# A two-layer decoder on one core: split context rows, tile-wise x loads, a new order in the experts' step

## Chip, core and metric

One core of a Trainium2 chip runs the whole program in one launch. The metric is the device time of that launch in microseconds (us), the median of the runs. All matrix products run on TensorE (PE); VectorE (DVE), ScalarE (ACT) and GpSimd (POOL) do the rest, and SyncE (SP) issues most of the DMAs.

## What is computed

x is [4, 512, 512] in float32: B = 4 sequences of S = 512 tokens, width D = 512, so T = 2048 token rows. Two decoder layers follow each other; each has attention, an attention over a context `ctx` [4, 512, 512], and a mixture of experts. The reference ends with these lines:

```python
x = x + _L0_attn_ref(_layernorm(x), Wq, Wk, Wv, Wo)          # 32 heads of 16, 8 kv heads, rope
x = x + _L0_xattn_ref(_layernorm(x), ctx, ctx, gamma)        # 8 heads, on the transposed view
x = x + _L0_ffn_ref(_layernorm(x), ...)                      # 8 experts of 352 units, top 2
x = x + _L1_attn_ref(_layernorm(x), w_qkv, w_proj, q_gain)   # 16 heads of 32, causal
x = x + _L1_xattn_ref(_layernorm(x), ctx, mask)              # below
x = x + _L1_ffn_ref(_layernorm(x), ...)                      # 16 experts of 256 units, top 2
```

The parts that the change touches most are the "memory" and the routed experts:

```python
def _L1_xattn_ref(hidden_states, memory_tokens, memory_mask):
    scores = jnp.einsum('bsd,bmd->bsm', hidden_states, memory_tokens) * scale
    scores = jnp.where(memory_mask[:, None, :], scores, neg_inf)
    attn = jax.nn.softmax(scores, axis=-1)
    readout = jnp.einsum('bsm,bmd->bsd', attn, memory_tokens)

for e in range(N_EXPERTS):                      # _L1_ffn_ref; combine is 0 but for the top 2
    h = jax.nn.silu(flat @ Wu[e]) * (flat @ Wg[e])
    out = out + combine[:, e:e + 1] * (h @ Wd[e])
```

## The kernel before

**Precision.** A float32 operand is split in two: `hi` is the value cast to the type fp32r, `lo` is the value minus `hi`. A product is made as three passes of PE (hi·hi, hi·lo, lo·hi). So nearly every operand needs a cast and a subtraction on some engine first.

**Phases.** The program is a row of phases with a barrier of all engines behind each: qkv0 (0 to 130 us), attn0 (130 to 580), proj0, cross0, ffn0route (957 to 1135), ffn0experts (1135 to 1455), ffn0shared (to 1588), qkv1 (from 1595), attn1, proj1, memory1 (2058 to 2208), ffn1route (2211 to 2353), ffn1experts (to 2645), ffn1shared (to 2738). Inside a phase each engine has its own program; semaphores tie them. A phase works on NT = 16 tiles of P = 128 token rows, NTB = 4 to a sequence. `pipeline` (line 67) and `unrolled` (line 81) run a step function for bases 0, 1, 2, ...; in the step of base s, stage j works on item s - j. `pipeline` makes a hardware loop of the middle, `unrolled` writes every step out.

**qkv, memory and route** start with the layer norm of x. `load_x` (line 121) brings one sequence, 4 tiles of rows, as one DMA with a semaphore of its own, and `tile_stats` (line 127) makes DVE wait for the sequence that a tile belongs to. In qkv (lines 233 on) SyncE issues the first sequence, ident and the weights, then the other sequences; in the route phase (lines 2443 on) the first sequence, the constants, and the rest.

**attn0** (paired attention, lines 880 to 1070) makes 16 units of work over NS = 4 buffers `k_st` and `q_st`. Each `k_st` has, besides the rows of k, two groups of rows that hold ones; in a later pass they add the running maximum (`attn_max_lo` and its fellows in `q_st`) to the scores. SyncE loads ident, waits for POOL's memset of `ones`, copies the ones into the four buffers by eight small DMAs (line 891), and then steps through the units, whose k and q it loads (line 904 on). PE waits ahead of its first product for ident, for the ones and for the filled parts of v. ACT first fills parts of v with ones. POOL has a side job, `context_split` (line 1568): for each sequence it loads the context's rows, splits them, and stores them to the DRAM arrays ctx_hi and ctx_lo, which cross0 reads.

**memory1** (lines 1996 to 2240) needs the context of each sequence twice: transposed (`kT_hi`, `kT_lo`, for the scores) and as rows (`m_hi`, `m_lo`, for the readout). SyncE loads ident and the mask, then x's first sequence, and then 16 raw halves of 0.5 MB, two of each kind to a sequence, through two buffers `raw`. POOL casts and subtracts each (32 operations); from the third half on SyncE waits for POOL to be done with a buffer. x's other sequences are issued behind the fourth half. PE's scores of a sequence wait for all four halves of it (`lo_made`).

**The expert phases** (lines 2757 to 3026). The route phase has sorted the 2T = 4096 pairs of token and expert into tiles of 128 rows that each belong to one expert, 40 tiles in layer 0 and 48 in layer 1 (`m.tiles`), and written a plan of the experts' numbers. Each tile is one step:
- SyncE loads the tile's row numbers, then the expert's up and gate weights `up_raw` (128 x 2816 floats in layer 0, 128 x 2048 in layer 1) and its down weights `dn_raw` (128 x 1536 and 128 x 1024), into two buffers each.
- POOL gathers the rows x (indirect DMA), then makes `dn_lo` = dn_raw - dn_hi (line 2883). Ahead of each gather it does a small addition on a tile `spare`.
- ACT, in this order: `hT_hi` (cast of the transposed h of the tile before, L2898), `up_hi` half 0 (L2890), `silu` (L2910), `xT_hi` (L2916), `up_hi` half 1, `dn_hi` (L2923), `y` (copy of the output).
- DVE, in this order: `hT_lo` (L3002), `up_lo` half 0 (L2994), `xT_lo` (L3013), `h` = up_ps x silu (L3020), `up_lo` half 1 (L2994).
- PE: the gate product (L2941), the up product, the transposes of x (L2967), those of h (L2951), and the down product of the tile before.

A step of base s works on tile s - 3 in the up halves and x's transposes, on s - 4 in gate, up, h and the down weights, on s - 5 in hT and y. The gate product of a tile needs both halves of its `up_hi` and `up_lo`.

## Time and profile before

| | us |
|---|---|
| median of 3 runs | 2746.02 |
| lowest and highest | 2740.64, 2747.05 |
| the profiled execution | 2739.86 |
| its span, from first to last instruction | 2738.3 |

| engine | busy us | share |
|---|---|---|
| PE | 2212.9 | 81% |
| DVE | 1751.6 | 64% |
| ACT | 1226.8 | 45% |
| POOL | 1206.9 | 44% |

The shares are means over phases with different limits; in the page's 40 slices PE's busy share goes from under 50% at the phases' starts to over 90% within them. The mean granted clock of TensorE is 0.904 of full speed. The times below are from one profiled execution, and a row's idle time names what ended it. A DMA's issue and its data's use are separate rows.

### The profile page before, as it was taken

How to read it: one execution, taken by the hardware profiler on the slowest of the kernel's cores; microseconds unless marked ns; L12 is line 12 of the kernel's file. 1: busy time of each engine (PE TensorE's matmuls, PEld its weight loads, DVE VectorE, ACT ScalarE, POOL GpSimd, SP SyncE). 2: the span in 40 equal slices, each digit the busy share in tenths (PEclk: the TensorE clock that was granted, in tenths of full speed). 3: DMA queues.
4: the chain of work that ended last, by engine and by line, in shares of the span. 5: the costliest groups of instructions: out<-in, count | busy, mean ns of one | idle time of the engine just before them, and what ended most of it. 6: DMA issues, size and time to landing. Idle time of an engine off the chain costs nothing. (4 is left out here: it accounts for less than half of the span.)

```text
span 2738.3 us, 41536 instructions
## 1 busy us (share of the span) xinstructions
PE 2212.9 (81%) x12096; PEld 1566.9 (57%) x12096; DVE 1751.6 (64%) x3169; ACT 1226.8 (45%) x1730; POOL 1206.9 (44%) x1152
## 2 busy tenths in 40 slices
PE   6678999956899649699997946699794959599979
PEld 5523333335556327588886935355373736488878
DVE  6458888826566474288885759566336665377755
ACT  2326777732433212288783224255431212388851
POOL 1235433332234346199994102122236134488862
PEclk9859999978899869899998979599897979799999
DMA  5552222137677352334335433444245142466555
GB/s 167 172 195 95 66 65 63 56 96 247 167 175 181 95 199 30 107 131 157 118 100 181 167 138 95 115 110 109 80 166 184 56 174 45 130 204 196 184 172 187
DMA packets 262184, 368.02 MB, mean 134 GB/s; under 512 B 61624, under 2 KB 142808, under 8 KB 258216
## 3 DMA queue, kind: packets, MB, share of 16 engines
q1 hardware_dynamic: 184232, 263.03, 30.8%
q0 software_dynamic: 35584, 82.46, 10.2%
q10 hardware_dynamic: 42240, 20.98, 2.6%
q8 instruction: 62, 1.02, 0.2%
q14 instruction: 66, 0.54, 0.1%
HBM read 365.03 MB, written 118.17 MB: 176 GB/s over the span
## 5 line engine op out<-in xcount | busy, mean ns | idle before, releaser
L1058 DVE TENSOR_REDUCE attn_neg_max<-attn_s_ps 128x1 f32<-128x512 f32 x512 | 323.0, 684 | 85.9 <-PE attn_s_ps L1002 85.7
L965 ACT ACTIVATE attn_probs<-attn_st_ps 128x1024 f32<-128x1024 f32 x256 | 254.4, 1024 | 147.4 <-PE attn_st_ps L983 146.3
L1002 PE MATMUL attn_s_ps<-attn_k_st,attn_q_st 48*128 48x512 f32 x512 | 207.1, 485 | 55.0 <-DMA attn_k_st<-kT_parts 33.7
L1002 PEld LDWEIGHTS attn_s_ps<-attn_k_st,attn_q_st 48*128 48x128 f32 x512 | 91.7, 198 | 223.7 <-DVE attn_neg_max L1058 175.4
L2994 DVE TENSOR_TENSOR ffn0experts_up_lo<-ffn0experts_up_raw,ffn0experts_up_hi 128x1408 fp32r<-128x1408 f32 x80 | 189.7, 2372 | 40.9 <-ACT ffn0experts_up_hi L2890 40.9
L2883 POOL TENSOR_TENSOR ffn0experts_dn_lo<-ffn0experts_dn_raw,ffn0experts_dn_hi 128x1536 fp32r<-128x1536 f32 x40 | 186.8, 4670 | 19.2 <-ACT ffn0experts_dn_hi L2923 17.3
L2994 DVE TENSOR_TENSOR ffn1experts_up_lo<-ffn1experts_up_raw,ffn1experts_up_hi 128x1024 fp32r<-128x1024 f32 x96 | 143.1, 1491 | 48.4 <-ACT ffn1experts_up_hi L2890 48.4
L1545 DVE CUSTOM_DVE_ANT_0 attn_masked<-attn_s_ps,attn_mask 128x512 f32<-128x512 f32 (+3 forms) x256 | 120.9, 490 | 80.4 <-PE attn_s_ps L1483 78.2
L432 POOL TENSOR_TENSOR qkv_q_cos<-qkv_qkv,qkv_cos 128x640 f32<-128x640 f32 x32 | 53.9, 1686 | 246.5 <-ACT qkv_qkv L378 246.5
L983 PE MATMUL attn_st_ps<-attn_q_st,attn_k_st 50*128 50x512 f32 x512 | 160.3, 458 | 2.1 <-DMA attn_q_st<-attn_max_lo 1.1
L2883 POOL TENSOR_TENSOR ffn1experts_dn_lo<-ffn1experts_dn_raw,ffn1experts_dn_hi 128x1024 fp32r<-128x1024 f32 x48 | 136.9, 2851 | 37.5 <-ACT ffn1experts_dn_hi L2923 37.5
L1453 ACT ACTIVATE attn_probs<-attn_st_ps 128x1024 f32<-128x1024 f32 (+3 forms) x128 | 89.7, 707 | 118.9 <-PE attn_st_ps L1470 118.0
L1021 PE MATMUL attn_o_ps<-attn_probs,attn_v 128*32 128x512 f32 x1024 | 141.3, 625 | 0.3
L1425 POOL TENSOR_SCALAR_AFFINE_SELECT attn_probs<-attn_probs 128x256 f32<-128x256 f32 x128 | 52.0, 406 | 173.3 <-ACT attn_probs L1453 173.1
L2890 ACT ACTIVATE ffn0experts_up_hi<-ffn0experts_up_raw 128x1408 fp32r<-128x1408 f32 x80 | 110.2, 1378 | 35.4 <-DMA ffn0experts_up_raw<-in_w_up 35.4
L1254 PE MATMUL cross_o_ps<-cross_probs,cross_v 128*128 128x512 f32 x256 | 120.3, 592 | 0.0
L2890 ACT ACTIVATE ffn1experts_up_hi<-ffn1experts_up_raw 128x1024 fp32r<-128x1024 f32 x96 | 101.5, 1057 | 41.0 <-DMA ffn1experts_up_raw<-in_w_up 40.9
L1483 PE MATMUL attn_s_ps<-attn_k_st,attn_q_st 96*128 96x512 f32 (+3 forms) x256 | 102.4, 410 | 19.2 <-DMA attn_v<-v 14.0
L1299 DVE TENSOR_REDUCE cross_neg_max<-cross_s_ps 128x1 f32<-128x512 f32 x128 | 82.2, 679 | 46.7 <-PE cross_s_ps L1238 46.5
L1206 ACT ACTIVATE cross_probs<-cross_st_ps 128x1024 f32<-128x1024 f32 x64 | 65.5, 1024 | 99.7 <-PE cross_st_ps L1223 99.7
L1483 PEld LDWEIGHTS attn_s_ps<-attn_k_st,attn_q_st 96*128 96x128 f32 x256 | 52.4, 206 | 85.1 <-DVE attn_top L1545 53.7
L919 POOL DMA_DIRECT2D attn_v<-v x32 | 25.4, 795 | 152.1 <-PE attn_o_ps L1021 99.0
(578 smaller groups left out, 6895.2 us busy)
## 6 DMA issues: line engine op xcount, KB each, us to landing
ffn0experts_up_raw<-in_w_up SPq DMA_DIRECT2D x40, 1408.0 KB
ffn1experts_up_raw<-in_w_up SPq DMA_DIRECT2D x48, 1024.0 KB
ffn0experts_dn_raw<-in_w_down SPq DMA_DIRECT2D x40, 768.0 KB
ffn1experts_dn_raw<-in_w_down SPq DMA_DIRECT2D x48, 512.0 KB
qT_parts<-qkv_qT_hi ACTq DMA_DIRECT2D x48, 256.0 KB
attn_q_st<-qT_parts SPq DMA_DIRECT2D x128, 96.0 KB
attn_q_st<-qT_parts SPq DMA_DIRECT2D x48, 256.0 KB, 3.7
ffn_y<-ffn1experts_y SPq DMA_DIRECT2D x48, 256.0 KB, 3.1
```

The source lines that it names most:

```text
L965: act.activation(probs[g][:, :, :], st_ps[g % 2][:, :, :], ACT.Exp, scale=scale).then_inc(exp_ready, 1)
L983: mm = pe.matmul(st_ps[g % 2][:, r, :], k_st[p][half, kc * P:(kc + 1) * P], q_st[p][half, hp, :], start=True, stop=True)
L1002: pe.matmul(s1_ps[BANK[g]][:, :], q_st[p][half, hp, qt * P:(qt + 1) * P], k_st[p][half, :], start=True, stop=True).then_inc(s1_ready, 1)
L1021: mm = pe.matmul(o_ps[32 * h:32 * h + 32, :], v[p][:, kc, :], probs[2 * kc + h // 2][:, h % 2, :], start=kc == 0, stop=kc == KC - 1)
L1058: dve.tensor_reduce(neg_max[p % 2][:, col:col + 1], s1_ps[BANK[g]][:, :], AX.X, ALU.max, negate=True).then_inc(s1_read, 1)
L1254: mm = pe.matmul(o_ps[:, :], v[p][:, kc, :], probs[2 * st.slot(stage, 2) + g][:, b, :], start=kc == 0, stop=kc == KC - 1)
L1453: act.activation(probs[g][:, :, q0:S], st_ps[g % 2][:, :, q0:S], ACT.Exp, scale=scale).then_inc(exp_ready, 1)
L1483: pe.matmul(s1_ps[at % 2][:, 0:keys], q_st[p][0:ROWS, h, qt * P:(qt + 1) * P], k_st[p][0:ROWS, 0:keys], start=True, stop=True).then_inc(s1 ...
L1545: dve.tensor_tensor_reduce(masked[k % 2][:, 0:keys], s1_ps[place(t, n) % 2][:, 0:keys], mask[:, S - keys:S], 1.0, 3.0 * NEG, ALU.add, ALU. ...
L2883: pool.tensor_tensor(dn_lo[p][:, :, :], dn_raw[p][:, :, :], dn_hi[p][:, :, :].bitcast(F32), ALU.subtract).then_inc(dn_lo_ready, 1)
L2890: act.activation(hi[:, chunks, :], raw[:, chunks, :], ACT.Copy).then_inc(up_hi_ready, 1)
L2994: dve.tensor_tensor(lo[:, chunks, :], raw[:, chunks, :], hi[:, chunks, :].bitcast(F32), ALU.subtract).then_inc(up_lo_ready, 1)
```

## The change

- **x.** The first sequence of x that qkv, memory and route read comes as four DMAs of one tile each, with a semaphore per tile (`load_first_x`, `x_semaphores`).
- **attn0.** SyncE starts with the first unit's loads; ident comes behind them, in the step of base 1. The eight DMAs of ones move to ACT's queue. PE's waits for ones, ident and v's fills stand where each is first used.
- **memory1.** `m_hi` and `m_lo` are loaded from ctx_hi and ctx_lo, which attn0's side job wrote; only the transposed context is loaded raw, in 8 halves, and split by POOL (16 operations in place of 32). x's first sequence is issued ahead of ident and the mask, the others ahead of the first wait for POOL. PE waits for `m_in` ahead of the readout, and its steps are written out.
- **Experts.** One tile less: 39 and 47. POOL's additions on `spare` go, and its steps are written out. ACT makes `up_hi` half 0 first, then `y` (one step later than before, at stage 6), then `hT_hi`; DVE makes `up_lo` half 0 ahead of `hT_lo`. The scratch y has 128 rows less.

The diff, without most of its context lines:

```diff
@@ -118,15 +118,27 @@
         self.nc.all_engine_barrier()
+def x_semaphores(sem, first):
+    shared = [sem(f"x_loaded{b}") for b in range(B)]
+    return [sem(f"x_loaded_tile{t}") if t // NTB == first else shared[t // NTB] for t in range(NT)]
...
     for b in batches:
-        e.dma_start(x[:, NTB * b:NTB * (b + 1), :], x_in[b * S:(b + 1) * S, :].rearrange("(c p) d -> p c d", p=P)).then_inc(x_loaded[b], 16)
+        e.dma_start(x[:, NTB * b:NTB * (b + 1), :], x_in[b * S:(b + 1) * S, :].rearrange("(c p) d -> p c d", p=P)).then_inc(x_loaded[NTB * b], 16)
+def load_first_x(e, x, x_in, x_loaded, b):
+    for t in range(NTB * b, NTB * (b + 1)):
+        e.dma_start(x[:, t, :], x_in[t * P:(t + 1) * P, :]).then_inc(x_loaded[t], 16)
 def tile_stats(dve, n, t, x, x_loaded, stats, mean_var, ln_step):
-    dve.wait_ge(x_loaded[t // NTB], 16)
+    dve.wait_ge(x_loaded[t], 16)
@@ -202,7 +214,7 @@
         w_lo_ready = sem("w_lo_ready")
-        x_loaded = [sem(f"x_loaded{b}") for b in range(B)]
+        x_loaded = x_semaphores(sem, 0)
@@ -232,7 +244,7 @@
         def _(sp):
-            load_x(sp, x, x_in, x_loaded, (0,))
+            load_first_x(sp, x, x_in, x_loaded, 0)
@@ -884,13 +896,9 @@
         def _(sp):
-            sp.dma_start(ident[:, :], ident_dram).then_inc(consts_in, 16)
-            sp.wait_ge(ones_set, 1)
-            for p in range(NS):
-                for r in range(2):
-                    sp.dma_start(k_st[p][64 * r + ROWS:64 * r + TOP, :].bitcast(F32), ones[0:2, :]).then_inc(ones_in, 16)
-            def step(st):
+            def step(st):
+                if st.turn is None and st.base == 1:
+                    sp.dma_start(ident[:, :], ident_dram).then_inc(consts_in, 16)
@@ -944,6 +952,9 @@
             for p in range(NS):
+                for r in range(2):
+                    act.dma_start(k_st[p][64 * r + ROWS:64 * r + TOP, :].bitcast(F32), ones[0:2, :]).then_inc(ones_in, 16)
+            for p in range(NS):
@@ -967,12 +978,10 @@
         def _(pe):
-            pe.wait_ge(consts_in, 16)
-            pe.wait_ge(ones_in, 16 * 2 * NS)
-            pe.wait_ge(filled, NS)
...
                 t, p = st.item(3), st.slot(3)
+                if st.first(3) and g == 0:
+                    pe.wait_ge(ones_in, 16 * 2 * NS)
@@ -1004,6 +1013,8 @@
                 t, p = st.item(2), st.slot(2)
+                if st.first(2):
+                    pe.wait_ge(consts_in, 16)
@@ -1015,6 +1026,8 @@
                     pe.wait_ge(v_in[p], 16 * st.uses(stage))
+                    if st.first(stage):
+                        pe.wait_ge(filled, NS)
@@ -1993,7 +2006,8 @@
     return prepare
-def memory_phase(nc, name, x_in, x_out, ctxT_raw, ctx_rows, mask_u8, ident_dram):
+def memory_phase(nc, name, x_in, x_out, ctxT_raw, ctx_split, mask_u8, ident_dram):
@@ -2038,7 +2052,8 @@
         lo_made = sem("lo_made")
-        x_loaded = [sem(f"x_loaded{b}") for b in range(B)]
+        x_loaded = x_semaphores(sem, 0)
+        m_in = [sem(f"m_in{b}") for b in range(B)]
@@ -2063,20 +2078,19 @@
         def _(sp):
+            load_first_x(sp, x, x_in, x_loaded, 0)
...
             sp.dma_start(mask[:, :, :], mask_u8).then_inc(consts_in, 16)
-            load_x(sp, x, x_in, x_loaded, (0,))
-            for n in range(4 * B):
-                if n >= 2:
-                    sp.wait_ge(hi_made, n - 1)
-                    sp.wait_ge(lo_made, n - 1)
-                b, half = n // 4, slice(n % 2 * KD // 2, (n % 2 + 1) * KD // 2)
-                src = ctxT_raw[b] if n // 2 % 2 == 0 else ctx_rows[b * S:(b + 1) * S, :].rearrange("(c p) d -> p c d", p=P)
-                sp.dma_start(raw[n % 2][:, :, :], src[:, half, :]).then_inc(raw_in[n % 2], 16)
-                if n == 3:
+            for b in range(B):
+                for n in range(2 * b, 2 * b + 2):
+                    if n >= 2:
+                        sp.wait_ge(hi_made, n - 1)
+                        sp.wait_ge(lo_made, n - 1)
+                    sp.dma_start(raw[n % 2][:, :, :], ctxT_raw[b][:, n % 2 * KD // 2:(n % 2 + 1) * KD // 2, :]).then_inc(raw_in[n % 2], 16)
+                if b == 0:
                     load_x(sp, x, x_in, x_loaded, (1, 2, 3))
+                for dst, src in zip((m_hi, m_lo), ctx_split):
+                    sp.dma_start(dst[:, b, :, :].bitcast(F32), src[b * S:(b + 1) * S, :].rearrange("(c p) d -> p c d", p=P)).then_inc(m_in[b], 16)
@@ -2088,12 +2102,12 @@
         def piece(n, which):
-            return ((kT_hi, kT_lo), (m_hi, m_lo))[n // 2 % 2][which][:, n // 4, n % 2 * KD // 2:(n % 2 + 1) * KD // 2, :]
+            return (kT_hi, kT_lo)[which][:, n // 2, n % 2 * KD // 2:(n % 2 + 1) * KD // 2, :]
...
             pool.memset(ones_raw[:, :], 1.0).then_inc(ones_set, 1)
-            for n in range(4 * B):
+            for n in range(2 * B):
@@ -2144,7 +2158,7 @@
                     pe.wait_ge(xT_lo_ready, t + 1)
-                    pe.wait_ge(lo_made, t // NTB * 4 + 4)
+                    pe.wait_ge(lo_made, t // NTB * 2 + 2)
@@ -2165,6 +2179,7 @@
                     pe.wait_ge(pT_lo_ready, t + 1)
+                    pe.wait_ge(m_in[t // NTB], 32)
@@ -2173,7 +2188,7 @@
                     mm.then_inc(y_ready, 1)
-            pipeline(pe, NT, 4, step)
+            unrolled(pe, NT, 4, step)
@@ -2365,7 +2380,8 @@
         filled = sem("filled")
-        x_loaded = [sem(f"x_loaded{g}") for g in range(TG)]
+        order = [tile_of(NTB * g) // NTB for g in range(TG)]
+        x_loaded = x_semaphores(sem, order[0])
@@ -2442,8 +2458,7 @@
         def _(sp):
-            order = [tile_of(NTB * g) // NTB for g in range(TG)]
-            load_x(sp, x, x_in, x_loaded, order[0:1])
+            load_first_x(sp, x, x_in, x_loaded, order[0])
@@ -2765,11 +2780,13 @@
     ph = Phase(nc, name)
-    U, UC, NTL, NE = m.units, m.chunks, m.tiles, m.routed
+    U, UC, NE = m.units, m.chunks, m.routed
+    NTL = 2 * T // P + NE - 1
+    HALF = m.tiles // 2
...
         ident = sb("ident", [P, P])
-        plan = sb("plan", [1, NTL, 2], I32)
+        plan = sb("plan", [1, m.tiles, 2], I32)
@@ -2785,7 +2802,6 @@
         y = [sb(f"y{p}", [P, D]) for p in range(2)]
-        spare = sb("spare", [P, 2])
@@ -2794,7 +2810,6 @@
         pads_set = sem("pads_set")
-        spare_step = sem("spare_step")
@@ -2830,7 +2845,7 @@
             def tile_of(st, stage):
-                return st.item(stage) // 2 + st.slot(stage, 2) * (NTL // 2)
+                return st.item(stage) // 2 + st.slot(stage, 2) * HALF
@@ -2858,22 +2873,16 @@
             for p in range(2):
-                sp.wait_ge(stored[p], 16 * (NTL // 2))
+                sp.wait_ge(stored[p], 16 * ((NTL + 1 - p) // 2))
...
         def _(pool):
-            pool.memset(spare[:, :], 0.0).then_inc(spare_step, 1)
-            pool.wait_ge(spare_step, 1)
...
                         pool.wait_ge(x_ps_ready, t - 3)
-                    pool.wait_ge(spare_step, t + 1)
-                    pool.tensor_tensor(spare[:, 1:2], spare[:, 0:1], spare[:, 0:1], ALU.add).then_inc(spare_step, 1)
@@ -2881,7 +2890,7 @@
                     pool.tensor_tensor(dn_lo[p][:, :, :], dn_raw[p][:, :, :], dn_hi[p][:, :, :].bitcast(F32), ALU.subtract).then_inc(dn_lo_ready, 1)
-            pipeline(pool, NTL, DEPTH, step, 4)
+            unrolled(pool, NTL, DEPTH, step, 4)
@@ -2890,18 +2899,24 @@
             def step(st):
+                if st.live(3):
+                    t, p = st.item(3), st.slot(3, 2)
+                    act.wait_ge(up_in[p], 16 * st.uses(3, 2))
+                    if st.reused(3, 2):
+                        act.wait_ge(up_ready, t - 1)
+                    split_half(0, up_hi[p], up_raw[p])
+                if st.live(6):
+                    t, p = st.item(6), st.slot(6, 2)
+                    act.wait_ge(down_ready, t + 1)
+                    if st.reused(6, 2):
+                        act.wait_ge(stored[p], 16 * (st.uses(6, 2) - 1))
+                    act.activation(y[p][:, :], y_ps[p][:, :], ACT.Copy).then_inc(y_ready, 1)
...
                     act.activation(hT_hi[p][:, :, :], h_ps[:, :, :], ACT.Copy).then_inc(hT_hi_ready, 1)
-                if st.live(3):
-                    t, p = st.item(3), st.slot(3, 2)
-                    act.wait_ge(up_in[p], 16 * st.uses(3, 2))
-                    if st.reused(3, 2):
-                        act.wait_ge(up_ready, t - 1)
-                    split_half(0, up_hi[p], up_raw[p])
@@ -2921,12 +2936,6 @@
                     act.activation(dn_hi[p][:, :, :], dn_raw[p][:, :, :], ACT.Copy).then_inc(dn_hi_ready, 1)
-                if st.live(5):
-                    t, p = st.item(5), st.slot(5, 2)
-                    act.wait_ge(down_ready, t + 1)
-                    if st.reused(5, 2):
-                        act.wait_ge(stored[p], 16 * (st.uses(5, 2) - 1))
-                    act.activation(y[p][:, :], y_ps[p][:, :], ACT.Copy).then_inc(y_ready, 1)
@@ -2994,17 +3003,17 @@
             def step(st):
+                if st.live(3):
+                    t, p = st.item(3), st.slot(3, 2)
+                    if st.reused(3, 2):
+                        dve.wait_ge(up_ready, t - 1)
+                    split_half(0, t, up_lo[p], up_raw[p], up_hi[p])
...
                     dve.tensor_tensor(hT_lo[p][:, :, :], h_ps[:, :, :], hT_hi[p][:, :, :].bitcast(F32), ALU.subtract).then_inc(hT_lo_ready, 1)
-                if st.live(3):
-                    t, p = st.item(3), st.slot(3, 2)
-                    if st.reused(3, 2):
-                        dve.wait_ge(up_ready, t - 1)
-                    split_half(0, t, up_lo[p], up_raw[p], up_hi[p])
@@ -3324,7 +3333,7 @@
     x_early = scratch("x_early", [EARLY * P, D])
-    y = scratch("y", [m.slots, D])
+    y = scratch("y", [m.slots - P, D])
@@ -3370,7 +3379,7 @@
     out_proj_phase(nc, "proj1", attnT, w_proj1, x3, x4, True, True, sums=sums, inverses=inverses, spread_dram=head_spread0)
-    memory_phase(nc, "memory1", x4, x5, ctx_chunks, ctx_rows, ctx_mask, ident)
+    memory_phase(nc, "memory1", x4, x5, ctx_chunks, ctx_split, ctx_mask, ident)
```

## Rows read from the trace of the kernel before

**Rows 1.** Instructions of the tiles x_ps: ns min/median/max, then first and last start, us.
```profile
L2967 PE MATMUL ffn0experts_x_ps<-ffn0experts_ident,ffn0experts_x x160: 270/272/446, 1147.9 to 1438.3; 128*128 128x128 f32 x160
...
L2967 PE MATMUL ffn1experts_x_ps<-ffn1experts_ident,ffn1experts_x x192: 270/273/444, 2371.2 to 2632.3; 128*128 128x128 f32 x192
```

**Rows 2.** Timeline, one step of ffn0experts: start us, duration us, engine, line, tiles [idle before <-releaser].
```profile
1293.67 4.73 POOL L2883 TENSOR_TENSOR ffn0experts_dn_lo<-ffn0experts_dn_raw,ffn0experts_dn_hi 128x1536 fp32r<-128x1536 f32 x1
...
1295.09 0.43 PE L2941 MATMUL ffn0experts_gate_ps<-ffn0experts_up_hi,ffn0experts_xT_hi 128*128 128x352 f32 x1 [0.46 <-DVE ffn0experts_up_lo L2994]
...
1295.36 0.56 DVE L3002 TENSOR_TENSOR ffn0experts_hT_lo<-ffn0experts_h_ps,ffn0experts_hT_hi 128x384 fp32r<-128x384 f32 x1 [0.32 <-ACT ffn0experts_hT_hi L2898]
...
1296.63 3.25 DVE L2994 TENSOR_TENSOR ffn0experts_up_lo<-ffn0experts_up_raw,ffn0experts_up_hi 128x1408 fp32r<-128x1408 f32 x1 [0.72 <-ACT ffn0experts_up_hi L2890]
...
1299.53 1.48 ACT L2923 ACTIVATE ffn0experts_dn_hi<-ffn0experts_dn_raw 128x1536 fp32r<-128x1536 f32 x1
...
1300.84 1.61 DVE L2994 TENSOR_TENSOR ffn0experts_up_lo<-ffn0experts_up_raw,ffn0experts_up_hi 128x1408 fp32r<-128x1408 f32 x1
...
1301.09 4.72 POOL L2883 TENSOR_TENSOR ffn0experts_dn_lo<-ffn0experts_dn_raw,ffn0experts_dn_hi 128x1536 fp32r<-128x1536 f32 x1
...
1301.57 0.49 PE L2951 MATMUL ffn0experts_h_ps<-ffn0experts_ident,ffn0experts_h 128*128 128x128 f32 x3
```

**Rows 3.** Timeline of POOL and DVE in qkv0 and in qkv1.
```profile
53.68 1.55 POOL L432 TENSOR_TENSOR qkv_q_cos<-qkv_qkv,qkv_cos 128x640 f32<-128x640 f32 x1 [4.07 <-ACT qkv_qkv L378]
...
53.90 1.36 DVE L140 TENSOR_SCALAR qkv_var_eps<-qkv_mean_var 128x4 f32<-128x4 f32 x1
...
1696.66 0.83 DVE L320 TENSOR_TENSOR qkv_q_rot<-qkv_q_cos,qkv_head_scale 128x640 f32<-128x640 f32 x1
...
1696.85 2.03 POOL L432 TENSOR_TENSOR qkv_q_cos<-qkv_qkv,qkv_cos 128x640 f32<-128x640 f32 x1 [4.97 <-ACT qkv_qkv L378]
...
1697.40 1.76 DVE L330 TENSOR_SCALAR qkv_xn<-qkv_x,qkv_mean_var,qkv_rstd 128x512 f32<-128x512 f32 x1
```

**Rows 4.** Windows in ffn1route: stretch, us, busy of PE, PEld, DVE, ACT, POOL, PEclk, DMA, GB/s.
```profile
2332.60:2335.40 2.80, 0.00 (x1) 0.00 (x1) 1.38 (x2) 1.23 (x2) 1.98 (x3) 0.97 0.13 10
2335.40:2338.80 3.40, 3.40 (x8) 2.74 (x9) 0.00 (x0) 0.00 (x0) 2.79 (x3) 0.52 0.08 5
```

**Rows 5.** Timeline, steps of ffn1experts.
```profile
2502.75 1.21 DVE L2994 TENSOR_TENSOR ffn1experts_up_lo<-ffn1experts_up_raw,ffn1experts_up_hi 128x1024 fp32r<-128x1024 f32 x1
...
2503.36 2.85 POOL L2883 TENSOR_TENSOR ffn1experts_dn_lo<-ffn1experts_dn_raw,ffn1experts_dn_hi 128x1024 fp32r<-128x1024 f32 x1 [0.30 <-ACT ffn1experts_dn_hi L2923]
...
2504.01 0.39 PE L2941 MATMUL ffn1experts_gate_ps<-ffn1experts_up_hi,ffn1experts_xT_hi 128*128 128x256 f32 x1 [0.23 <-DVE ffn1experts_up_lo L2994]
...
2504.51 0.42 DVE L3002 TENSOR_TENSOR ffn1experts_hT_lo<-ffn1experts_h_ps,ffn1experts_hT_hi 128x256 fp32r<-128x256 f32 x1 [0.55 <-ACT ffn1experts_hT_hi L2898]
...
2508.76 2.86 POOL L2883 TENSOR_TENSOR ffn1experts_dn_lo<-ffn1experts_dn_raw,ffn1experts_dn_hi 128x1024 fp32r<-128x1024 f32 x1 [0.29 <-ACT ffn1experts_dn_hi L2923]
```

**Rows 6.** Timeline of attn0's start, SyncE's queue and PE.
```profile
130.96 5.07 SPq L891 DMA_DIRECT2D attn_k_st<-attn_ones  x8
...
136.07 1.57 SPq L904 DMA_DIRECT2D attn_q_st<-qT_parts  x2
...
147.95 1.19 PE L1002 MATMUL attn_s_ps<-attn_k_st,attn_q_st 48*128 48x512 f32 x3 [24.94 <-DMA attn_k_st<-kT_parts]
...
163.39 1.22 PE L1002 MATMUL attn_s_ps<-attn_k_st,attn_q_st 48*128 48x512 f32 x3 [5.55 <-DMA attn_k_st<-kT_parts]
```

**Rows 7.** Timeline of DVE at the start of memory1.
```profile
2061.26 0.21 DVE L2182 CAST memory_ones<-memory_ones_raw 1x128 fp32r<-1x128 f32 x1 [6.36 <-DMA memory_mask<-in_ctx_mask]
...
2080.09 0.69 DVE L132 BATCH_NORM_STATS2 memory_stats<-memory_x 128x6 f32<-128x512 f32 x1 [9.13 <-DMA memory_x<-x]
```

**Rows 8.** Timeline of DVE at the start of qkv0 and of ffn1route.
```profile
13.46 0.69 DVE L132 BATCH_NORM_STATS2 qkv_stats<-qkv_x 128x6 f32<-128x512 f32 x1 [2.05 <-DMA qkv_x<-in_x]
...
2222.42 0.70 DVE L2615 CAST ffn1route_r_hi<-ffn1route_r_raw 128x64 fp32r<-128x64 f32 x1 [1.71 <-DMA ffn1route_r_bias<-in_bias]
```

## The prediction

> **What bounds the kernel now.** I read the page's time slices first, then the timeline at the head of each phase that the diff touches, then the waits of the two expert phases, and last single steps of these. The phases run one after another behind barriers, so a microsecond counts only where it shortens a phase. Two sorts of places matter: the ramps, where TensorE (PE) is idle until the first data have come, and the expert phases, which repeat one step.
>
> The expert phases are the longest regular stretch. From the first to the last transposition of x, ffn0experts takes 39 steps in 290.4 us (7.45 each) and ffn1experts 47 in 261.1 us (5.56 each) [rows 1]. What sets the 7.41 us of a regular step is neither PE nor VectorE (DVE) nor GpSimd (POOL) alone, but a thing that DVE and POOL hold in turn [rows 2]. POOL's dn_lo starts at 1293.67 and ends at 1298.40. DVE's first half of up_lo (L2994, "lower half 0" below) starts at 1296.63 and takes 3.25 us, though the second half, of the same shape, takes 1.61 at 1300.84: it ends 1.48 us after dn_lo did. The next dn_lo starts at 1301.09 while the second half runs until 1302.45, and ends at 1305.81, 3.36 us after it. So subtractions with two SBUF operands exclude each other: 3.36 (dn_lo) + 1.48 (half 0) + 0.96 (from its end at 1299.88 to 1300.84, xT_lo and h, which take their first operand from PSUM and were not slowed) + 1.61 (half 1) = 7.41. That is the period. PE waits 0.46 us per step for half 1 and needs 6.97 by itself (from the gate product at 1295.09 to the end of the h transposes at 1302.06).
>
> **The expert phases after the change.** One step less is run in each: 38 and 46 intervals, worth 7.45 and 5.56 us. ScalarE (ACT) now makes upper half 0 ahead of y and hT_hi, and DVE makes lower half 0 ahead of hT_lo. ACT's later operations stay where they are: silu waits for the gate product, so dn_hi still ends at 1301.01, 5.92 us after the gate product began, and dn_lo still asks at +6.00 (1301.09). The removed spare addition on POOL and its unrolled loop cost or save nothing while dn_lo waits for dn_hi anyway; what hid them is that wait. What does move is DVE: hT_lo lay before half 0, in time that POOL used anyway. It now lies between half 0 and half 1, where nobody holds the shared resource. Its 0.56 us, less 0.08 of overlap as between neighbours on DVE (0.09 in [rows 3]: 1697.49 against 1697.40), push half 1 back by 0.48. Today half 1 asks 0.25 us before dn_lo (1300.84 against 1301.09). After the change it would ask 0.23 us after it.
>
> Who asks first matters for a whole instruction. In qkv0, POOL started at 53.68 and a 4-column DVE operation at 53.90 took 1.36: it ended at 55.26, just after POOL's end at 55.23. A lead of 0.22 was enough for POOL. And a waiting POOL is served before DVE's next operation: at 1696.66 to 1697.49 DVE multiplied, POOL asked at 1696.85, and DVE's next one (1697.40) took 1.76 us, until 1699.16: only after POOL's end at 1698.88 did it go on [rows 3]. So a step goes like this, from its gate product:
>
> long step: dn_lo is granted at 6.00 and holds until 9.4; half 1 ends at 10.95; the next gate product starts then, and PE has idled some 4 us (10.95 less its 6.97).
>
> After such a gap the clock falls. At 2332.6 PE idled 2.8 us; in the next 3.4 us the granted clock was 0.52 [rows 4]. So 3.4 us of work at 1.2 instead of 2.4 GHz, 1.7 us lost per long step.
>
> short step: DVE had run ahead, asks for half 1 right after h, before dn_hi is done, and PE sets the time: 6.97 + 1.7 = 8.67.
>
> third step: dn_lo was granted 0.35 before the step began and is released at +3.0; half 0, hT_lo, xT_lo and h bring the request for half 1 to 3.0 + 2.92 = 5.95, against 6.00 for dn_lo: near a tie. If DVE gets it, the step takes 7.6 and the one after it is long again (request at 6.2 against 6.0); if POOL does, this one is long.
>
> The mean is (10.95 + 8.67 + 7.6) / 3 = 9.07, or (10.95 + 8.67) / 2 = 9.81 with the tie lost; without the fall of the clock it would be 8.5. I take 9.07, since a lead on paper of 0.05 is still a lead: 38 x 9.07 = 344.7, that is +54 us, with bounds of +33 (8.5) and +82 (9.81).
>
> In ffn1experts the lead of half 1 is larger: 2502.75 against 2503.36, 0.61 us [rows 5]. hT_lo there is 0.42 us, 0.34 net, so DVE still asks first by 0.27 and the order holds; the step grows by that: 5.40 (from dn_lo to dn_lo, 2503.36 to 2508.76) + 0.34, with dn_lo's later start taken as 0.04, gives 5.78. 46 x 5.78 = 265.9. Today 47 x 5.40 is 253.8, 7.3 under the 261.1: some five steps are about 1.5 us longer, as a weight load comes late. In these half 1 will come after dn_hi, and each becomes a long step: dn_lo granted 4.75 after the gate product (2504.01 to 2508.76 [rows 5]), 2.25 of holding (2.85 less the 0.60 it waited for half 1), 1.21 for half 1 and 0.04, in all 8.25; then one of PE's 5.17 (5.40 less its wait of 0.23), plus 1.7 for the clock. The pair takes 3.56 us more than two regular steps: five times that, +18. Sum 283.9 against 261.1: +23 us. Bounds: +9 if none of them flips and half of the 7.3 stays, +87 if all steps do (below).
>
> **The ramps.** Attention's first unit: SyncE's queue (SPq) issues the eight rows of ones from 130.96 for 5.07 us, then the first unit's q at 136.07; PE starts at 147.95 [rows 6]. The eight DMAs move to ACT's queue, where 5.1 us lie ahead of the fills of v and the table load, whose results are wanted only after the first unit's scores; the identity moves behind the first unit (one more issue of SPq out of the way). The loads start 5.7 us earlier, but meet the context load of POOL's side job, so I count 5 for the first unit. The second unit (163.39) had to share with that job's stores and would now be mostly in before them: up to 10. What is late next is the third and fourth unit's load, which pass through the same DMA engines as the side job: I take 7, between 3 and 12. The three waits of PE move behind work and cost nothing.
>
> Memory: DVE reaches the second batch's rows at 2070.95 and waits 9.13 us, until 2080.09 [rows 7]. These rows are now issued before any wait on POOL, and land some 10 us earlier. But the mask, for which DVE waits until 2061.26, now comes behind 1 MB of x, for which I count about 3 us of the 9.13. That leaves 6, plus about 1 for fewer POOL splits in DVE's way. POOL's eight splits less save nothing further, as PE is busy throughout in the phase's second half. The two loads per batch of split rows add 4 MB in all, half a phase ahead of need. I take 7, between 4 and 10. Unrolling PE's code there is put at nothing (PE had no gap at the loop's end), within 2 us either way.
>
> First tiles row by row in qkv0, qkv1 and both routes: their first batch's statistics come earlier, but the next thing DVE needs is late anyway: in qkv0 the second batch of x, at 13.46 after a wait of 2.05, in ffn1route the constants, at 2222.42 after a wait of 1.71 [rows 8]; qkv1 and ffn0route repeat the pattern. Three more issues of SyncE come ahead of those; the queue holds enough bytes to cover them. Zero, between -1 and +1 each.
>
> **Sum.** +54 + 23 - 7 - 7 = +63 us. The profiled execution took 2739.9 (span 2738.3 and 1.6 around it); the median of the runs is 2746.0, 0.2% above it. Forecast: 2809.
>
> **Rivals.**
>
> The order holds (half 1 before dn_lo) in ffn0experts too, because the race is lost by POOL: for it speaks how small 0.23 us is. Then steps are 7.41 + 0.48 = 7.89: 38 x 7.89 = 299.8 (+9), and ffn1experts +9: with the ramps +4, 2750. The decision falls where dn_lo asks later than half 1, +6.48 from the gate product.
>
> The Trainium skill, SBUF — State Buffer, "SBUF: two separate sides", says that the shared port pair is an exclusive lock held for a whole instruction by whoever starts first, and that a DMA issued on GpSimd cannot write its descriptors while DVE holds it. By the first half the long steps come; by the second the gather, no longer kept behind half 0 by the spare addition, might end late enough for dn_lo to ask after half 1, which is this rival's 2750.
>
> The change helps: DVE and ACT run ahead and PE sets the step, 6.97 and 5.17. 38 x 6.97 = 264.9 (-26) and 46 x 5.17 = 237.8 (-23), with the ramps -63: 2677. It needs lower half 0 to be served before dn_lo; but dn_hi ends before ACT has even started upper half 0 of the next tile, so POOL waits already. This speaks against it.
>
> Worse: ffn1experts flips in every step, from a lead of 0.27 lost to a few late semaphores: (8.25 + 5.17 + 1.7) / 2 = 7.56, 46 x 7.56 = 347.8 (+87) in place of +23: 2873.
>
> The change doesn't bring the ramps (another load holds the data back): forecast + 14, 2823, inside the forecast's own range.
>
> **How the numbers follow.** Forecast 0.55 (own range 2780 to 2845), order holds 0.15, helps 0.15, worse 0.10, and 0.05 for what I don't see. The range reaches over all but the helping case and the unseen: 2722 to 2875. A measurement of this kernel tells 0.3% (8 us) from no change. Faster 0.20 (the helping case, and the order held with good ramps), within 0.3% 0.10, slower 0.70.
>
> **What would show it.** In the profile after: in ffn0experts dn_lo starting before half 1, half 1 about 4.9 us long in every second or third step, steps of 11 and 9 in turn, a granted clock well under 0.99 there; in ffn1experts steps of 5.8. First score product of attention at about 143, of memory some 6 us sooner after its phase's start. Wrong would be equal steps under 7.4 with half 0 at 1.6 us: then the shared resource is not handed out as I read it. Equal steps of 7.9 would mean that only the race went the other way.

## The result, and the profile after

The changed kernel takes 2848.5 us (2845.31 to 2859.04, 4 runs) beside 2743.3 us for the kernel before in the same session. The ratio is 1.0392, 95% interval 1.0357 to 1.0427: 3.9% slower, 105 us. The forecast was 2809, with a range of 2722 to 2875.

The head of the page after, with the granted clock of its 40 slices:

```profile
span 2849.1 us, 40816 instructions
...
PE 2272.9 (80%) x12020; PEld 1612.9 (57%) x12020; DVE 1837.8 (65%) x3159; ACT 1212.6 (43%) x1716; POOL 1127.0 (40%) x1042
...
PEclk9868999978999589788888887779987979799999
```

The span grew by 110.8 us. PE is busy for 60 us more although its list is 76 products shorter: the products ran at a lower clock. DVE is busy for 86 us more with a shorter list, since its operations wait for the shared resource while they count as busy. POOL's busy time fell by 80 us: the additions on `spare` (107.5) and half of memory's splits (27.5) are gone, and dn_lo of ffn0experts is busy for 29 less, since less of it is such waiting; the gathers on the other hand are busy for 74 more, and dn_lo of ffn1experts for 10 more. In ffn0experts (slices 17 to 22) PEclk reads 788888, where the page before has 899998.

Where the time lies can be read from `silu`, of which each step of the expert phases has one. Before, then after (ns min/median/max, first and last start in us):

```profile
L2910 ACT ACTIVATE ffn0experts_silu<-ffn0experts_gate_ps x40: 463/464/467, 1156.5 to 1445.6; 128x352 f32<-128x352 f32 x40
...
L2910 ACT ACTIVATE ffn1experts_silu<-ffn1experts_gate_ps x48: 362/384/385, 2378.2 to 2637.6; 128x256 f32<-128x256 f32 x48
```

```profile
L2925 ACT ACTIVATE ffn0experts_silu<-ffn0experts_gate_ps x39: 463/463/465, 1162.1 to 1549.0; 128x352 f32<-128x352 f32 x39
...
L2925 ACT ACTIVATE ffn1experts_silu<-ffn1experts_gate_ps x47: 383/384/387, 2484.4 to 2750.2; 128x256 f32<-128x256 f32 x47
```

ffn0experts went from 289.1 us (39 intervals of 7.41) to 386.9 us (38 of 10.18): +97.8. ffn1experts went from 259.4 us to 265.8 (46 of 5.78): +6.4. Everything else together makes +6.6 in this pair of executions.

A timeline of ffn0experts after (start us, duration us), one long step from gate product to gate product; these rows answer to [rows 2]:

```profile
1307.10 1.61 DVE L3003 TENSOR_TENSOR ffn0experts_up_lo<-ffn0experts_up_raw,ffn0experts_up_hi 128x1408 fp32r<-128x1408 f32 x1
...
1307.40 4.67 POOL L2892 TENSOR_TENSOR ffn0experts_dn_lo<-ffn0experts_dn_raw,ffn0experts_dn_hi 128x1536 fp32r<-128x1536 f32 x1 [7.32 <-ACT ffn0experts_dn_hi L2938]
...
1308.63 4.92 DVE L3003 TENSOR_TENSOR ffn0experts_up_lo<-ffn0experts_up_raw,ffn0experts_up_hi 128x1408 fp32r<-128x1408 f32 x1
...
1308.77 0.42 PE L2950 MATMUL ffn0experts_gate_ps<-ffn0experts_up_hi,ffn0experts_xT_hi 128*128 128x352 f32 x1
...
1312.23 2.16 POOL L2886 DMA_INDIRECT ffn0experts_x<-ffn_xn,ffn0experts_idx  x1 [0.16 <-issue]
...
1313.19 1.48 ACT L2938 ACTIVATE ffn0experts_dn_hi<-ffn0experts_dn_raw 128x1536 fp32r<-128x1536 f32 x1
...
1313.48 0.54 DVE L3016 TENSOR_TENSOR ffn0experts_hT_lo<-ffn0experts_h_ps,ffn0experts_hT_hi 128x384 fp32r<-128x384 f32 x1
...
1314.55 0.51 DVE L3029 TENSOR_TENSOR ffn0experts_h<-ffn0experts_up_ps,ffn0experts_silu 128x352 f32<-128x352 f32 x1
...
1314.75 3.48 POOL L2892 TENSOR_TENSOR ffn0experts_dn_lo<-ffn0experts_dn_raw,ffn0experts_dn_hi 128x1536 fp32r<-128x1536 f32 x1 [0.36 <-ACT ffn0experts_dn_hi L2938]
...
1314.98 4.73 DVE L3003 TENSOR_TENSOR ffn0experts_up_lo<-ffn0experts_up_raw,ffn0experts_up_hi 128x1408 fp32r<-128x1408 f32 x1
...
1318.37 2.17 POOL L2886 DMA_INDIRECT ffn0experts_x<-ffn_xn,ffn0experts_idx  x1
...
1319.76 0.66 PE L2950 MATMUL ffn0experts_gate_ps<-ffn0experts_up_hi,ffn0experts_xT_hi 128*128 128x352 f32 x1 [2.92 <-DVE ffn0experts_up_lo L3003]
```

From 1308.77 to 1319.76 the long step takes 10.99 us. POOL's dn_lo of 1307.40 holds the shared resource to 1312.07, half 0 (1308.63) needs 4.92 us for that reason, hT_lo, xT_lo and h follow, and half 1 asks at 1314.98. But dn_lo has asked at 1314.75, 0.23 us sooner, and half 1 ends only at 1319.71, just ahead of the gate product. In a short step half 1 asks first (in the one before, at 1307.10, against 1307.40 for dn_lo). So the distances from silu to silu alternate without exception from the second pair on: 12.7, 7.8, 12.7, 7.8. A pair takes 20.5 us either way; from gate product to gate product it is 10.99 and some 9.5, since the products at the lower clock lie between the gate product and silu.

Windows of the changed kernel: the gap ahead of that gate product, three stretches behind it, and the phase (columns as in [rows 4]):

```profile
1316.70:1319.70 3.00, 0.14 (x2) 0.00 (x0) 3.00 (x2) 0.91 (x2) 2.86 (x2) 0.86 0.00 0
1319.70:1325.00 5.30, 5.24 (x19) 5.17 (x20) 2.01 (x3) 0.92 (x2) 0.84 (x1) 0.50 0.77 246
1325.00:1326.00 1.00, 1.00 (x6) 1.00 (x5) 0.69 (x1) 1.00 (x2) 0.00 (x0) 0.64 0.87 357
1326.00:1327.00 1.00, 1.00 (x8) 1.00 (x7) 0.00 (x0) 1.00 (x2) 0.00 (x0) 1.00 0.83 300
1170.00:1530.00 360.00, 292.47 (x1399) 265.66 (x1398) 277.16 (x177) 207.94 (x246) 217.81 (x70) 0.83 0.29 95
```

Behind a gap of 3 us PE's clock was granted at 0.50, the lower of its two levels, for some 6 us: all of the first 5.3, about 0.7 of the microsecond behind them (its mean is 0.64), and then no more.

### The profile page after: what moved, and what is told of

The parts are those of the page before. It is cut to its first block and busy times, and to the rows that moved or that the text cites. A ratio compares the mean times of both kernels' runs of the same rounds, so it can differ in the third digit from the quotient of the medians.

```text
span 2849.1 us, 40816 instructions
## 1 busy us (share of the span) xinstructions
PE 2272.9 (80%) x12020; PEld 1612.9 (57%) x12020; DVE 1837.8 (65%) x3159; ACT 1212.6 (43%) x1716; POOL 1127.0 (40%) x1042
## 5 line engine op out<-in xcount | busy, mean ns | idle before, releaser
L3003 DVE TENSOR_TENSOR ffn0experts_up_lo<-ffn0experts_up_raw,ffn0experts_up_hi 128x1408 fp32r<-128x1408 f32 x78 | 244.5, 3168 | 15.2 <-ACT ffn0experts_up_hi L2899 15.1
L2892 POOL TENSOR_TENSOR ffn0experts_dn_lo<-ffn0experts_dn_raw,ffn0experts_dn_hi 128x1536 fp32r<-128x1536 f32 x39 | 157.8, 4045 | 158.9 <-ACT ffn0experts_dn_hi L2938 158.9
L3003 DVE TENSOR_TENSOR ffn1experts_up_lo<-ffn1experts_up_raw,ffn1experts_up_hi 128x1024 fp32r<-128x1024 f32 x94 | 193.7, 2067 | 37.3 <-ACT ffn1experts_up_hi L2899 37.0
L2892 POOL TENSOR_TENSOR ffn1experts_dn_lo<-ffn1experts_dn_raw,ffn1experts_dn_hi 128x1024 fp32r<-128x1024 f32 x47 | 146.7, 3121 | 46.9 <-ACT ffn1experts_dn_hi L2938 46.9
L2950 PE MATMUL ffn0experts_gate_ps<-ffn0experts_up_hi,ffn0experts_xT_hi 128*128 128x352 f32 x156 | 68.6, 440 | 61.6 <-DVE ffn0experts_up_lo L3003 45.4
L2886 POOL DMA_INDIRECT ffn0experts_x<-ffn_xn,ffn0experts_idx x39 | 80.4, 2061 | 53.8 <-DMA ffn0experts_idx<-ffn_token_of_slot 47.9
```

Of the source, the lines that this page charges most:

```text
L2892: pool.tensor_tensor(dn_lo[p][:, :, :], dn_raw[p][:, :, :], dn_hi[p][:, :, :].bitcast(F32), ALU.subtract).then_inc(dn_lo_ready, 1)
L3003: dve.tensor_tensor(lo[:, chunks, :], raw[:, chunks, :], hi[:, chunks, :].bitcast(F32), ALU.subtract).then_inc(up_lo_ready, 1)
```

## The experiments

All ratios are against the kernel before, run on the same chip; the 95% interval stands behind them.

**1. The old order back, all else changed.** In the changed kernel the ACT and DVE blocks of the experts' step (the hunks at lines 2890, 2921 and 2994 of the diff) go back; shortened to the order:

```diff
 # ACT
-split_half(0), y (stage 6), hT_hi, silu, xT_hi, split_half(1), dn_hi
+hT_hi, split_half(0), silu, xT_hi, split_half(1), dn_hi, y (stage 5)
 # DVE
-split_half(0), hT_lo, xT_lo, h, split_half(1)
+hT_lo, split_half(0), xT_lo, h, split_half(1)
```

> The changed kernel with the order of ACT's and DVE's operations in the experts' step put back; all other parts of the change stay. Theory (the new order loses the race for the resource that DVE and POOL hold in turn, and nothing else costs much): steps of 7.41 and 5.40 us again in the expert phases, one fewer in each, so -13 us for these; memory -3, attention between -5 and +7. In all 2725 to 2745. Rival (the unrolled POOL, the missing spare addition or the other parts cost the time): steps over 8 us in ffn0experts, 2800 or more.

Measured: 2726.0 us, ratio 0.9918 (0.9894 to 0.9941). The steps are 7.41 and 5.40 us again, one fewer in each phase. So all of the loss comes from the order, and what is left of the change is a gain of 0.8% (one tile less in each phase is worth 7.4 + 5.4 us of it, memory about 5). The rival (unrolled POOL, the missing spare addition) is out.

**2. The new order alone**, in the kernel before: the same edit the other way round, with + and - exchanged, and no other hunk of the diff.

> The kernel before with the new order of ACT's and DVE's operations alone; 40 and 48 tiles, and the spare addition on POOL stays. Theory: ffn0experts alternates between steps of 12.7 and 7.8 us, ffn1experts takes 5.73 us a step: +110 and +15, in all about 2865. Rival (the spare addition matters, for without it POOL's gather is not held back): ffn0experts stays at 7.9 us a step or less, about 2770.

Measured: 2857.3 us, ratio 1.0407 (1.0362 to 1.0452). With the spare addition in place the steps alternate too, so that addition neither protects nor harms. Nor does the gather (L2886) decide. In the changed kernel it runs from 1312.23 to 1314.39 (the POOL rows of the timeline above), is over before dn_hi is (1314.67), and dn_lo waits for dn_hi. This run gives one thing more. Among its first eight pairs five are of about 11.0 and 6.8 us, mixed with longer ones (11.8 and 7.5, say); from the twentieth step on all are 12.7 and 7.8. Windows over the first two pairs and a late one, from silu to silu, show what differs, the granted clock (the column behind POOL):

```profile
1169.17:1187.02 17.85, 14.13 (x82) 12.66 (x81) 15.26 (x11) 11.73 (x15) 13.83 (x7) 1.00 0.22 62
1187.02:1206.36 19.34, 15.61 (x82) 14.09 (x81) 15.57 (x11) 11.87 (x15) 14.14 (x7) 0.91 0.44 155
1335.80:1356.40 20.60, 16.91 (x82) 15.28 (x81) 15.73 (x11) 11.87 (x14) 14.43 (x7) 0.83 0.43 148
```

The first pair, 11.00 and 6.85, is 17.85 us at full clock, a late one 20.5: the fall of the clock costs 2.65 us a pair. The rest is 3.0 (17.85 against 2 x 7.41 = 14.82). Of this, 0.9 is hT_lo's own time in the chain, as the steps of 7.87 in experiment 3 show (2 x 0.46), and the remaining 2.1 the lost turn.

**3. A delay added.** In the changed kernel ACT's copy y moves from behind upper half 0 to directly ahead of dn_hi:

```diff
                 split_half(0, up_hi[p], up_raw[p])
-                ... y (L2913)
...
                 split_half(1, up_hi[p], up_raw[p])
+                ... y
                 ... dn_hi (L2938)
```

> The changed kernel with one operation of ACT moved: the copy y (0.60 us, some 0.5 in the chain) stands directly ahead of dn_hi instead of behind upper half 0. It delays dn_hi, and so POOL's request, by some 0.5 us, and does nothing for any other engine. Theory (who asks first keeps the resource for a whole instruction): half 1 now asks at 6.48 and dn_lo at about 6.5 or later from the gate product, so in most steps half 1 goes first; ffn0experts comes to 7.9 us a step, and the kernel to about 2760, 85 us faster for a delay added. Rival (the time goes by how much work lies on the engines, or dn_hi is on a chain to PE): no faster than 2848, or some us slower.

Measured: 2755.5 us, ratio 1.0034 (1.0012 to 1.0056); that is 93 us faster than the changed kernel. The timeline of this kernel shows the cause:

```profile
1299.82 0.43 PE L2950 MATMUL ffn0experts_gate_ps<-ffn0experts_up_hi,ffn0experts_xT_hi 128*128 128x352 f32 x1
...
1304.26 0.59 ACT L2932 ACTIVATE ffn0experts_y<-ffn0experts_y_ps 128x512 f32<-128x512 f32 x1
...
1304.73 1.49 ACT L2938 ACTIVATE ffn0experts_dn_hi<-ffn0experts_dn_raw 128x1536 fp32r<-128x1536 f32 x1
...
1306.03 1.61 DVE L3003 TENSOR_TENSOR ffn0experts_up_lo<-ffn0experts_up_raw,ffn0experts_up_hi 128x1408 fp32r<-128x1408 f32 x1
...
1306.30 4.70 POOL L2892 TENSOR_TENSOR ffn0experts_dn_lo<-ffn0experts_dn_raw,ffn0experts_dn_hi 128x1536 fp32r<-128x1536 f32 x1 [0.85 <-ACT ffn0experts_dn_hi L2938]
```

dn_hi ends at 1306.22, dn_lo asks at 1306.30, and half 1 has asked at 1306.03. From the gate product (1299.82) half 1 asks at +6.21, just as in the changed kernel, and dn_lo at +6.48 in place of +5.98: only dn_lo has moved. Half 1 has the lead, the steps are 7.87 us each from the fourth on, and the clock stays up (columns as above):

```profile
1170.00:1450.00 280.00, 251.72 (x1408) 221.85 (x1407) 275.12 (x177) 208.00 (x246) 236.42 (x70) 0.99 0.38 121
```

Half a microsecond more on ACT takes 93 us from the kernel. This is the run that tells the race from every account in which work or chain length sets the time.

**4. DVE's order or ACT's.** In the changed kernel the ACT part of the edit of experiment 1 alone (first run), and its DVE part alone (second run).

> The changed kernel with ACT's old order (hT_hi, upper half 0, ..., y last) and DVE's new one (lower half 0 ahead of hT_lo). Theory: it is DVE's order that puts hT_lo between the two halves and so loses the race; ACT's order has no share. ffn0experts alternates as in the changed kernel: 2840 to 2860. Rival (ACT's order, with upper half 0 and y ahead of hT_hi, is what delays half 1): about 2730.

> The changed kernel with DVE's old order (hT_lo ahead of lower half 0) and ACT's new one (upper half 0, y, hT_hi). Theory: steps of 7.41 and 5.40 us, as half 0 waits for POOL's release in any case: 2715 to 2740. Rival: hT_hi, now behind upper half 0 and y, delays hT_lo and with it everything on DVE, and the steps are 8 us or more: over 2760.

Measured: with DVE's new order alone 2848.6 us, ratio 1.0388 (1.0362 to 1.0413), steps of 12.7 and 7.8 but for the first five; with ACT's new order alone 2727.0, ratio 0.9940 (0.9919 to 0.9962), steps of 7.41. The whole loss is the place of hT_lo (0.54 us) on DVE.

**5. dn_hi early.** If half 1 can't be kept ahead of dn_lo, dn_lo can be put where DVE doesn't need the resource. In the changed kernel ACT makes dn_hi directly behind upper half 0:

```diff
                 split_half(0, up_hi[p], up_raw[p])
+                ... dn_hi
                 ... y
                 ... hT_hi
                 ... silu
                 ... xT_hi, split_half(1)
-                ... dn_hi
```

> The changed kernel with one operation of ACT moved: dn_hi stands directly behind upper half 0, ahead of y and hT_hi, and doesn't wait behind silu. Then dn_lo asks while DVE makes lower half 0, is granted right behind it and holds the resource while DVE makes hT_lo, xT_lo and h, which don't need it; half 1 comes next. Theory: 1.61 + 3.4 + 1.61 = 6.6 us of holding, under PE's own 6.97, so PE sets the step: 7.0 in ffn0experts, 5.2 in ffn1experts, in all about 2700. Rival (ACT becomes the bound, or silu behind dn_hi delays h): steps of 7.5 to 8, 2740 to 2770.

Measured: 2725.1 us, ratio 0.9932 (0.9913 to 0.9952): 123 us faster than the changed kernel, but 25 short of what the theory gave. The regular steps are 6.76 us (forecast 7.0) and 5.28 (forecast 5.2). Between them stand steps of 7.9 to 8.8 and of 6.3 to 7.3 us. What ended ACT's waits (us in total, times, longest) in ffn0experts and in ffn1experts tells why:

```profile
ACT ffn0experts_up_hi L2899 <- DMA ffn0experts_up_raw<-in_w_up: 21.5, 8, 3.0
...
ACT ffn1experts_up_hi L2899 <- DMA ffn1experts_up_raw<-in_w_up: 66.9, 17, 35.9
```

A new expert's weights are now late (in ffn1experts one wait, of 35.9, is the phase's start). The faster step has laid bare the weight loads. So this order by itself is no faster than the old one: experiment 1 took 2726.0 us. From first to last silu it has 271.2 us against 281.1 in ffn0experts, but 259.3 against 253.9 in ffn1experts.

**6. The loads in halves.** On top of 5, the up and gate weights come in two DMAs, each issued as soon as its half of the buffer is free (ACT waits for each half on a semaphore of its own):

```diff
-                    if st.reused(2, 2):
-                        sp.wait_ge(up_lo_ready, 2 * t - 2)
-                    sp.dma_start(up_raw[p][:, :, :], ..., cond=new).then_inc(up_in[p], 16)
+                    for h in range(2):
+                        if st.reused(2, 2):
+                            sp.wait_ge(up_lo_ready, 2 * t - 3 + h)
+                        part = slice(h * KD // 2, (h + 1) * KD // 2)
+                        sp.dma_start(up_raw[p][:, part, :], ..., cond=new).then_inc(up_in[p][h], 16)
```

> The kernel with dn_hi early, with the up and gate weights loaded in two DMAs, one per half, each with a semaphore of its own; the first one is issued as soon as half 0 of the buffer's last tile has been subtracted. In the profile of dn_hi_early ACT waited 21.5 us for these loads in ffn0experts (8 times) and 31 us beyond the first in ffn1experts (17 times), at the tiles where the expert changes, and each such step is 1.3 to 2 us longer than the rest. Theory (the load of a new expert's weights is the next bound): most of these steps come down to 6.8 and 5.3 us, 2690 to 2705. Rival (the load is bound by its bytes, and twice the DMAs only cost issue time): 2720 to 2735.

Measured: 2701.9 us, ratio 0.9819 (0.9782 to 0.9856). This is the fastest version, 1.8% under the kernel before and 5% under the changed one. ACT's waits for the loads, in the same two stretches:

```profile
ACT ffn0experts_up_hi L2901 <- DMA ffn0experts_up_raw<-in_w_up: 34.3, 2, 32.0
...
ACT ffn1experts_up_hi L2901 <- DMA ffn1experts_up_raw<-in_w_up: 41.9, 7, 32.9
```

In ffn0experts two waits are left, one of them the phase's start (32.0); in ffn1experts 7 of the 17, again with the start (32.9). The loads in halves were not run with the old order, so how the 24 us under experiment 1 divide between order and loads is not shown. A timeline of ffn0experts in this kernel shows the order that works:

```profile
1304.40 1.49 ACT L2915 ACTIVATE ffn0experts_dn_hi<-ffn0experts_dn_raw 128x1536 fp32r<-128x1536 f32 x1 [0.78 <-PE ffn0experts_y_ps L2992]
...
1305.97 3.54 POOL L2894 TENSOR_TENSOR ffn0experts_dn_lo<-ffn0experts_dn_raw,ffn0experts_dn_hi 128x1536 fp32r<-128x1536 f32 x1 [2.30 <-ACT ffn0experts_dn_hi L2915]
...
1306.79 0.56 DVE L3019 TENSOR_TENSOR ffn0experts_hT_lo<-ffn0experts_h_ps,ffn0experts_hT_hi 128x384 fp32r<-128x384 f32 x1 [0.89 <-ACT ffn0experts_hT_hi L2927]
...
1307.73 0.69 DVE L3025 TENSOR_TENSOR ffn0experts_xT_lo<-ffn0experts_x_ps,ffn0experts_xT_hi 128x512 fp32r<-128x512 f32 x1 [0.38 <-ACT ffn0experts_xT_hi L2939]
```

dn_hi ends at 1305.89, dn_lo runs from 1305.97 to 1309.51 without being slowed much (3.54 us; the shortest of this kernel is 3.47), and meanwhile DVE makes hT_lo and xT_lo, which take their first operand from PSUM, in their usual 0.56 and 0.69 us.

**7. Attention alone**, in the kernel before; of the diff only the hunks at lines 884 to 1015:

```diff
-            sp.dma_start(ident[:, :], ident_dram).then_inc(consts_in, 16)
...
-                    sp.dma_start(k_st[p]..., ones[0:2, :]).then_inc(ones_in, 16)
...
+                    act.dma_start(k_st[p]..., ones[0:2, :]).then_inc(ones_in, 16)
```

> The kernel before with attn0's part of the change alone: the rows of ones on ACT's queue, the first unit's loads first, ident behind them, PE's waits at their first use. The forecast of the prediction: 3 to 12 us faster, 7 most likely. Rival, from the profile of the changed kernel: PE waits 4 us less for data at the start, but it runs the same work while its clock still stands at 0.50, and attention as a whole ends no earlier: within 3 us of before.

Measured: 2744.4 us, ratio 0.9996 (0.9979 to 1.0012). That is the rival; the interval, from 6 us faster to 3 slower, leaves out the 7 of the forecast. PE does wait less for its data: first the kernel before, then this one (us in total, times, longest):

```profile
PE attn_s_ps L1002 <- DMA attn_k_st<-kT_parts: 33.7, 4, 24.9
```

```profile
PE attn_s_ps L999 <- DMA attn_k_st<-kT_parts: 28.0, 4, 23.3
```

The first product of the first and of the second unit, in this kernel (before: 147.95 and 163.39 [rows 6]):

```profile
145.56 1.22 PE L999 MATMUL attn_s_ps<-attn_k_st,attn_q_st 48*128 48x512 f32 x3 [23.33 <-DMA attn_k_st<-kT_parts]
...
155.97 1.30 PE L999 MATMUL attn_s_ps<-attn_k_st,attn_q_st 48*128 48x512 f32 x3 [0.50 <-DVE attn_neg_max L1059]
```

The phase's first DMA is issued at 129.73 here and at 130.41 before. Counted from it, the first unit starts 1.7 us earlier (15.8 in place of 17.5), the second 6.7 (26.2 in place of 33.0).

This shows in the work done by 190 us (first row of each; PE 32.74 us busy before, 39.24 now). Windows of before, of this kernel, and of the one of experiment 1, which has the same attention:

```profile
130.00:190.00 60.00, 32.74 (x83) 14.88 (x83) 30.27 (x52) 9.95 (x13) 27.18 (x18) 0.50 0.47 167
190.00:310.00 120.00, 109.51 (x613) 40.45 (x613) 98.31 (x169) 79.74 (x84) 53.29 (x89) 0.94 0.31 105
```

```profile
130.00:190.00 60.00, 39.24 (x103) 17.06 (x103) 33.51 (x57) 11.99 (x15) 26.17 (x18) 0.50 0.49 172
190.00:310.00 120.00, 109.69 (x620) 41.35 (x617) 99.53 (x172) 81.48 (x86) 56.84 (x94) 0.94 0.32 106
```

```profile
130.00:190.00 60.00, 37.42 (x98) 16.10 (x99) 31.75 (x54) 10.97 (x14) 24.49 (x18) 0.50 0.48 170
190.00:310.00 120.00, 109.56 (x525) 40.60 (x521) 84.67 (x145) 68.64 (x72) 51.33 (x80) 0.76 0.29 96
```

In the first 60 us the clock stands at 0.50 in all three. Behind 190 us it differs between executions of the same code, 0.94 here and 0.76 there, and attention's last score product starts at 545.3 us in the kernel before, at 546.9 in this one and at 561.5 in experiment 1. Over the profiles of this study it lies between 545.3 and 550.5 with the old attention (4 profiles) and between 542.7 and 561.5 with the new (8). The first transposition of attention's maxima, behind the second unit's first products, comes at 165.0 to 167.0 with the old and at 158.3 to 162.4 with the new. So some 6 us are won by then in the mean, and the two ranges don't meet; at the phase's end nothing of it can be seen any more. Whether chance alone swallows them, or the earlier start takes part in the lower clock, is not shown.

**8. Memory alone**, in the kernel before; of the diff the hunks at lines 1993 to 2173 and 3370, and in qkv and route the old load:

```diff
+            load_first_x(sp, x, x_in, x_loaded, 0)
             sp.dma_start(ident[:, :], ident_dram).then_inc(consts_in, 16)
             sp.dma_start(mask[:, :, :], mask_u8).then_inc(consts_in, 16)
-            load_x(sp, x, x_in, x_loaded, (0,))
...
+                for dst, src in zip((m_hi, m_lo), ctx_split):
+                    sp.dma_start(dst[:, b, :, :]..., src[...]).then_inc(m_in[b], 16)
```

> The kernel before with memory1's part of the change alone (rows loaded split, x ahead, its first sequence in four DMAs, PE's steps written out); qkv and route load x as before. The forecast: 4 to 10 us faster, 7 most likely. Rival, from the profile of the changed kernel: the first score product comes 5 us sooner, but the phase's later part gives 2 or more back: 1 to 4 us faster.

Measured: 2740.9 us, ratio 0.9985 (0.9966 to 1.0004), that is 4 us faster with an interval from 9 faster to 1 slower. The score products of before and of this kernel (first and last start):

```profile
L2155 PE MATMUL memory_s_ps<-memory_kT_hi,memory_xT_hi x64: 391/400/776, 2084.5 to 2196.9; 128*128 x40, 128*128 128x512 f32 x24
```

```profile
L2169 PE MATMUL memory_s_ps<-memory_kT_hi,memory_xT_hi x64: 392/399/775, 2081.6 to 2194.4; 128*128 128x512 f32 x64
```

The phase's first DMA was issued at 2058.1 before and at 2060.8 here, so the first product comes 20.8 us behind it instead of 26.4, and the last 133.6 instead of 138.8. In these two profiles the 5 us of the start are kept to the phase's end, which the rival denied; the measured time itself tells neither from the other, nor surely from no change. DVE's wait of 9.13 for x [rows 7] is gone, and the wait for the mask has grown from 6.36 to:

```profile
DVE memory_ones L2197 <- DMA memory_mask<-in_ctx_mask: 9.6, 1, 9.6
```

**9. x tile by tile alone**, in the kernel before, for qkv and route:

```diff
-            load_x(sp, x, x_in, x_loaded, (0,))
+            load_first_x(sp, x, x_in, x_loaded, 0)
```

> The kernel before with x's first sequence in four DMAs with a semaphore each, in qkv0, qkv1 and both route phases; memory1 is unchanged. The forecast: nothing (-4 to +4 us), as DVE's next wait ends no earlier. Rival: the first tiles' layer norm comes 2 us earlier in each of four phases and is kept, -5 to -8 us.

Measured: 2752.9 us, ratio 1.0014 (0.9992 to 1.0037): no difference that the measurement tells, as forecast. In qkv0 of its profile DVE's first statistics start at 4.64 us in place of 6.85, but those of the second sequence at 14.94 in place of 13.46 [rows 8]: the next data came later and took back the gain.

## Why the prediction was right, and where its size was off

**The mechanism held.** Half 1 was to ask 0.23 us behind dn_lo; the timeline has 1314.98 against 1314.75, in the steady alternation. The long step was to take 10.95; it takes 10.99. That the resource is held for a whole instruction, and that the start decides, is also what the Trainium skill says (SBUF — State Buffer, "Who interferes with whom": "Issue order, not op shape, decides who blocks"); the trace agrees, with 0.23 us deciding over 3.48. Experiments 2 to 4 show that it is this race, that DVE's order alone causes it, and that a delay of dn_lo's request cures it: the rival "the order holds" put its steps at 7.89, and experiment 3, which makes it hold, has 7.87. Its +6.48 for half 1's request, however, was hT_lo's 0.48 added to dn_lo's 6.00; added to half 1's own 5.75 it is 6.23, and the runs have 6.21.

**The term that was mis-sized is ffn0experts:** +54 forecast, +97.8 measured. Two steps of its working failed.
- The third step. It had dn_lo granted 0.35 us before the step began and released at +3.0, and half 1 then asking at 5.95 (3.0 + 2.92 is 5.92), just ahead of dn_lo. In the profile half 1 of the short step ends at 1308.71, 0.06 us before the gate product, dn_lo is released at +3.3 (1312.07 less 1308.77), half 1 asks at +6.21 (1314.98), and dn_lo at +5.98 (1314.75). The tie is lost every time, and there is no third kind of step. The prediction had this case as its bound, 9.81 a step in place of 9.07, which is 28 us more over 38 steps.
- The clock. 1.7 us was counted for a long step, from a stretch of 3.4 us at the lower level [rows 4]. Here the stretch behind the gap is some 6 us long, and experiment 2 puts the price at 2.65 us a pair: 0.95 more, or 18 us over 19 pairs. The short step, forecast at 8.67, takes some 9.5.

With both in place the sum is (11.0 + 6.85 + 2.65) / 2 = 10.25 a step, 389.5 us for 38, against the 386.9 measured. That is experiment 2's late pair carried over to this kernel, not a second proof of its parts. The 6.85 also shows that PE's own step is shorter than the 6.97 counted; in experiments 5 and 6 it is at most 6.76.

**ffn1experts:** the regular step was forecast at 5.78 and is 5.73. The +18 for late weight loads was wrong: such steps are followed by a shorter one (7.50 and 4.87 us, 0.9 over two regular ones) and don't fall into the alternation. +23 forecast, +6.4 measured. This error hid part of the first, so that the total came nearer than its largest term.

**Attention:** -7 forecast, nothing measured. "The loads start 5.7 us earlier" was right, from the phase's start on; the first unit gained 1.7 where 5 was counted, the second 6.7 where up to 10 was. The step that failed is that a start saved would be a phase saved: the phase's end varies by more, with the clock after the ramp.

**Memory:** -7 forecast, -5 in the profile of experiment 8 and -4 in its time, whose interval reaches to +1. The mask's cost, put at 3, is 3.2 (9.6 less 6.4). **x tile by tile:** 0 forecast, 0 measured.

The own range of the forecast ended at 2845, just under the time; only the wide one, drawn over the rivals too, has it. The helping rival's 2677 stands on the profiled 2739.9 where the other sums stand on 2746; on that it is 2683. "Worse" (ffn1experts flips too) came near it as a number, 2873, but did not happen.

## What to carry to other kernels

Where two engines hold something in turn for whole instructions, look in the timeline for the smallest lead between their requests before you reorder anything. Work that doesn't need the resource is free while the other engine holds it, and costs most between two of your own uses of it: it may hand over your turn. Put the long foreign instruction where your own engine has such work to do, as experiment 5 did, and then look for what the shorter step has laid bare: here that order brought nothing over the old one until the loads came in halves.

## What the runs showed that was not expected

- The fall of the clock behind a gap of 3 us lasted for some 6 us of work at 0.50 (1.2 in place of 2.4 GHz) and cost 2.65 us for each pair of steps, more than the lost turn itself (2.1).
- The new order alone (experiment 2) began with pairs of 11.0 and 6.8 us at a granted clock of 1.00, mixed with pairs of some 19.3 us at 0.91, and changed to 12.7 and 7.8 throughout in mid-phase. Why the clock withstood some of the gaps at first is left open.
- POOL's gather is slowed by DVE's subtractions. It took 0.97 us in the kernel before, where the spare addition let half 0 pass first, and 2.17 in the changed one. There it ended 0.84 us behind half 0 (1313.55 to 1314.39), and at 1318.37, beside half 1, 0.83 us behind that (1319.71 to 1320.54). So it seems to wait for the resource too. What the prediction quoted from the Trainium skill (SBUF — State Buffer, "SBUF: two separate sides") ties this stall to VectorE operations in a 2-port mode, as a copy in float32 is; here the operation is a subtraction of two SBUF operands, and the gather ends late all the same. It cost no time here, since dn_lo waited for dn_hi in any case.
- In attention the clock granted from 190 to 310 us was between 0.76 (last score product at 561.5) and 0.96 (542.7) for nearly the same work, a spread of 19 us at the phase's end.
